# The last chunk routed inside attention's block, with a projection by half precision pairs and weights laid over keys and values

**Profile.** The page is one execution under the profiler, slowest core; times in us unless marked ns, Lnnn a source line. Parts: engine busy times, 40 slices in busy tenths (PEclk is TensorE's granted clock), DMA queues, the critical chain, the costliest instruction groups (busy, mean ns, idle before and its releaser), DMA issues. The chain is left out here.

```text
span 2617.0 us, 51101 instructions
## 1 busy us (share of the span) xinstructions
PE 2180.6 (83%) x19150; PEld 985.8 (38%) x19151; DVE 1874.0 (72%) x2497; ACT 1471.2 (56%) x2047; POOL 649.3 (25%) x750
## 2 busy tenths in 40 slices
PE   3888736899999999999999999999795399999930
PEld 2444422222222222222222222222352299999930
DVE  7777525688989889998999999998452344444456
ACT  1344313567677777777777877778453133333335
POOL 3000023215544352222220000000134133333313
PEclk9898876889899999999999999999786599999965
DMA  2112245133522322411130000010233711111152
GB/s 85 36 62 81 81 97 88 37 93 120 138 79 103 80 95 73 93 61 60 48 77 29 28 16 28 28 38 12 89 101 108 275 48 48 49 48 48 42 193 83
DMA packets 104061, 196.10 MB, mean 75 GB/s; under 512 B 11840, under 2 KB 71744, under 8 KB 101696
## 3 DMA queue, kind: packets, MB, share of 16 engines
q1 hardware_dynamic: 79408, 99.70, 14.0%
q0 software_dynamic: 24464, 93.78, 10.3%
HBM read 91.71 MB, written 101.61 MB: 74 GB/s over the span
## 5 line engine op out<-in xcount | busy, mean ns | idle before, releaser
L952 ACT ACTIVATE a_P<-a_R 128x1024 f32<-128x1024 f32 (+3 forms) x1152 | 1091.3, 954 | 437.0 <-PE a_R L1153 410.9
L1011 DVE TENSOR_REDUCE a_mx<-a_R 128x2 f32<-128x1024 f32 (+1 forms) x1024 | 1187.8, 1204 | 160.5 <-PE a_R L1169 81.4
L1198 PE MATMUL a_O<-a_P,a_V 128*17 128x256 f32 (+4 forms) x8960 | 704.2, 387 | 33.1 <-ACT a_P L952 20.0
L1169 PE MATMUL a_R<-a_K,a_Q 48*128 48x512 f16 (+3 forms) x2304 | 438.3, 377 | 98.1 <-DMA a_V<-v_d 30.6
L1153 PE MATMUL a_R<-a_Q,a_K 49*128 49x512 f16 (+3 forms) x2304 | 440.0, 379 | 18.4 <-DVE a_mx L1011 16.0
L875 POOL TENSOR_SCALAR_AFFINE_SELECT a_P<-a_P 128x256 f32<-128x256 f32 x256 | 104.5, 408 | 1066.0 <-ACT a_P L952 1066.0
L1153 PEld LDWEIGHTS a_R<-a_Q,a_K 49*128 49x128 f16 x2304 | 111.4, 93 | 496.1 <-issue 254.2
L1600 ACT ACTIVATE e_g<-e_H,k_tri 128x256 f32<-128x256 f32 x312 | 130.9, 471 | 264.6 <-PE e_H L1652 264.6
L1198 PEld LDWEIGHTS a_O<-a_P,a_V 128*17 128x17 f32 x8960 | 152.5, 96 | 301.5 <-issue 225.4
L1169 PEld LDWEIGHTS a_R<-a_K,a_Q 48*128 48x128 f16 x2304 | 112.1, 94 | 291.1 <-ACT a_P L952 160.7
L1652 PE MATMUL e_H<-e_xT,W 128*128 128x256 f16 x1872 | 212.5, 274 | 5.1 <-DVE e_xT L1609 5.1
(11 more groups left out here) (256 smaller groups left out, 1690.8 us busy)
## 6 DMA issues: line engine op xcount, KB each, us to landing
places_d<-k_h POOLq DMA_DIRECT2D x45, 780.0 KB, 7.0
k_h<-in_w POOLq DMA_DIRECT2D x16, 1024.0 KB, 6.1
wt_d<-a_parts POOLq DMA_DIRECT2D x16, 1024.0 KB, 4.7
W<-wt_d SPq DMA_DIRECT2D x16, 1024.0 KB, 19.2
e_x<-places_d SPq DMA_DIRECT2D x39, 260.0 KB, 2.7
qk_d<-f_parts SPq DMA_DIRECT2D x8, 1024.0 KB, 5.4
a_Q<-qk_d SPq DMA_DIRECT2D x48, 128.0 KB, 5.2
a_K<-qk_d SPq DMA_DIRECT2D x48, 128.0 KB, 9.7
```

What stands on the lines that cost most here:

```text
L952: act.activation(Pt[:, n % P_SLOTS, :, c0:], R[:, 2 * slot:2 * slot + 2, c0:], ACT.Exp, scale=HD ** -0.5 / (QK_SCALE * QK_SCALE)).then_inc ...
L1011: dve.tensor_reduce(row.rearrange("p (b a t) -> p b a t", b=2, a=2)[:, :, pr, t], R[:, 2 * slot:2 * slot + 2, 0:width], AX.X, ALU.max).the ...
L1169: mm = pe.matmul(R[:, 2 * slot + b, at:at + width], queries(q)[rows, pair, t * P:(t + 1) * P], Kt[rows, pair, kk * CHUNK:kk * CHUNK + widt ...
L1198: mm = pe.matmul(O[h * VW:h * VW + HD + 1, cols], V[:, kk * TPC + j, g * GROUP + h, :], Pt[:, (2 * step + h // 2) % P_SLOTS, h % 2, cols], ...
```

**Timings so far.**

| | before |
|---|---|
| runs, median (lowest to highest) | 2624.5 us (2619.6 to 2624.81) |
| the profiled execution's own time | 2618.78 us |
| its span in the profile | 2617.0 us |
| TensorE busy | 2180.6 us, 83% |
| VectorE busy | 1874.0 us, 72% |
| ScalarE busy | 1471.2 us, 56% |
| GpSimd busy | 649.3 us, 25% |
| granted TensorE clock, mean | 0.906 |

**Reference program.**

```python
scores = jnp.einsum('bhqd,bhkd->bhqk', q, k) / jnp.sqrt(jnp.float32(hd))
scores = jnp.where(causal, scores, jnp.finfo(scores.dtype).min)
attn = jax.nn.softmax(scores, axis=-1)
o = jnp.einsum('bhqk,bhkd->bhqd', attn, v)
o = o.transpose(0, 2, 1, 3).reshape(b, s, d) @ w_o
h = layernorm(x + o, g1, b1)
probs = jax.nn.softmax(h @ wg, axis=-1)
topv, topi = jax.lax.top_k(probs, K)
topv = topv / topv.sum(-1, keepdims=True)
h1 = jax.nn.gelu(jnp.einsum('bsd,edf->ebsf', h, w1) + bb1[:, None, None, :])
y = jnp.einsum('ebsf,efd->ebsd', h1, w2) + bb2[:, None, None, :]
```

**Patch.** The route block is gone. Its work on chunk 7 follows the last unit inside the attention block, as more steps of the same walk, and so do the tile table, the scatters of chunks 5 to 7 and the loads of the weights. For this the weights share one buffer with the keys, values and other tiles of attention; four slabs lie where the last unit reads no keys and are loaded during that unit, the other twelve after it. The loads of scaled outputs are double buffered, and chunks 0 and 1 are both loaded in the last unit but one. For chunk 7 the sums are broadcast straight from the stored outputs and inverted after that, where before they were inverted, stored and loaded again. The out projection takes w_o, times 64, and its input each as a pair of half precision numbers, in three products instead of one in single precision; w_o is split on GpSimd at the start of attention, the input on VectorE in each chunk. The counts and the matrices that sum them are half precision too. The units go in upward order throughout.

```diff
-UNIT_ORDER = [(0, 0), (0, 1), (1, 0), (0, 2), (1, 1), (0, 3), (1, 2), (1, 3)]
-UNIT_ORDER += [(q, g) for q in range(2, CHUNKS) for g in range(GROUPS)]
+UNIT_ORDER = [(q, g) for q in range(CHUNKS) for g in range(GROUPS)]
...
+W_AHEAD = 4
...
+    yield "out", UNITS - 1
+    yield "reciprocal", EARLY
+    yield "norm", EARLY
+    yield "project", (EARLY, 0)
+    yield "project", (EARLY, 1)
+    for what in ("moments", "deviation", "affine", "turnh", "gate", "choose", "count", "place"):
+        yield what, EARLY
+    yield "table", EARLY
...
-        Kt = m.sb("K", [P, PAIRS, S], F16)
+        half = raw.shape[1] // 2
+        Kt = raw[:, 0:half].rearrange("p (a n) -> p a n", a=PAIRS)
+        rest = raw[:, half:2 * half].bitcast(F32)
+        ends = [0]
+        for n in (TILES * HEADS * (HD + 1), P_SLOTS * 2 * CHUNK, 2 * CHUNK, CHUNKS * Z_COLS):
+            ends.append(ends[-1] + n)
+        V, Pt, osb, z = (rest[:, a:b] for a, b in zip(ends, ends[1:]))
+        V = V.rearrange("p (t h d) -> p t h d", t=TILES, h=HEADS)
+        Pt = Pt.rearrange("p (s a n) -> p s a n", s=P_SLOTS, a=2)
+        osb = osb.rearrange("p (a n) -> p a n", a=2)
+        z = z.rearrange("p (q n) -> p q n", q=CHUNKS)
...
+        oS = m.sb("oS", [P, 2, DH, CHUNK], F16)
...
-            def load_early(c):
-
+            def rows_early(c):
                 b = c % 2
-                if c == 0:
-                    sp.wait_ge(s["scores"], at_unit_end(last_unit(EARLY - 1)))
-                    for k in range(2):
-                        sp.wait_ge(slab_out[k], 16 * len(SLABS) // 2)
                 ge(sp, s["proj"], 2 * (c - 1))
                 for k in range(DH):
                     sp.dma_start(oT[:, b, k], oT_d[c, k * (HD // DH):(k + 1) * (HD // DH)]
                                  .rearrange("d h n -> (d h) n")).then_inc(routed[b], 16)
-                sp.wait_ge(s["rz_out"], 16 * (c + 1))
-                ge(sp, s["oN"], c)
-                sp.dma_start(rz, rz_d[c].partition_broadcast(HD // DH)).then_inc(s["rz_in"], 16)
+                ge(sp, s["oN"], c - 1)
+                if c < EARLY:
+                    sp.wait_ge(s["rz_out"], 16 * (c + 1))
+                    sp.dma_start(rz[:, b], rz_d[c].partition_broadcast(HD // DH)).then_inc(routed[b], 16)
+                else:
+                    sp.dma_start(rz[:, b], oT_d[c, HD].partition_broadcast(HD // DH)).then_inc(routed[b], 16)
+
+            def u2_early(c):
+                b = c % 2
                 ge(sp, s["h"], TPC * (c - 1))
                 sp.dma_start(u2[:, b], u2_d.rearrange("(t p) d -> p t d", p=P)[:, c * TPC:(c + 1) * TPC, :])\
-                  .then_inc(routed[b], 16)
+                  .then_inc(u2_in[b], 16)
+
+            def load_weights(e, k):
+                sp.dma_start(slab_of(W, e, k), wt_d[2 * e + k].rearrange("p q (a b) -> p q a b", a=(DH, F // P)[k]))\
+                  .then_inc(s["weights"], 16)
...
                 if u == UNITS - 2:
-                    load_early(0)
-            for c in range(1, EARLY):
-                load_early(c)
+                    sp.wait_ge(s["scores"], at_unit_end(last_unit(EARLY - 1)))
+                    for k in range(2):
+                        sp.wait_ge(slab_out[k], 16 * len(SLABS) // 2)
+                    for c in range(2):
+                        rows_early(c)
+                        u2_early(c)
+            sp.wait_ge(s["scores"], at_unit_end(UNITS - 2))
+            for c in range(2, EARLY):
+                rows_early(c)
+                u2_early(c)
+                if c < 2 + W_AHEAD:
+                    load_weights(c - 2, 0)
+            u2_early(EARLY)
             send_o(UNITS - 1)
-            sp.wait_ge(s["rz_out"], 16 * len(Z_BLOCKS))
             for b in range(2):
                 sp.wait_ge(o_sent[b], 16 * GROUP * UNITS // 2)
+            rows_early(EARLY)
+            sp.wait_ge(s["scores"], at_unit_end(UNITS - 1))
+            sp.wait_ge(s["values"], STEPS_BEFORE[UNITS])
+            for e in range(EXPERTS):
+                for k in range(2):
+                    if k or e >= W_AHEAD:
+                        load_weights(e, k)
+            sp.wait_ge(s["weights"], 16 * 2 * EXPERTS)
...
+            def split_wo():
+
+                pool.wait_ge(s["consts"], CONSTS)
+                pool.tensor_scalar(whole_wo, whole_wo, W_SCALE, None, ALU.mult).then_inc(s["wo_scaled"], 1)
+                pool.wait_ge(s["wo_scaled"], 1)
+                pool.tensor_copy(wo[:, 0], whole_wo).then_inc(s["wo_high"], 1)
+                pool.wait_ge(s["wo_high"], 1)
+                pool.tensor_tensor(wo[:, 1], whole_wo, wo[:, 0], ALU.subtract).then_inc(s["wo_low"], 1)
+
+            split_wo()
...
-            pool.wait_ge(queued["sent"], SCATTERS * SCATTERED)
+            pool.wait_ge(s["scores"], at_unit_end(UNITS - 1))
+            for x, pattern in ((grid, [[0, EXPERTS], [PLACES, TILES]]), (tl, [[1, TILE_SLOTS], [0, EXPERTS]])):
+                pool.iota(x, pattern=pattern, base=0, channel_multiplier=0,
+                          allow_small_or_imprecise_dtypes=True).then_inc(s["grid"], 1)
+            for c in range(SCATTERED, CHUNKS):
+                scatter(c)
+            pool.wait_ge(queued["sent"], SCATTERS * CHUNKS)
...
-                dve.wait_ge(s["rz_in"], 16 * (c + 1))
-                dve.tensor_tensor(oT[:, b], oT[:, b], rz.unsqueeze(1).broadcast_to([P, DH, CHUNK]), ALU.mult)\
+                ge(dve, s["recip"], int(c == EARLY))
+                dve.tensor_tensor(oT[:, b], oT[:, b], rz[:, b].unsqueeze(1).broadcast_to([P, DH, CHUNK]), ALU.mult)\
                    .then_inc(s["oN"], 1)
+                dve.wait_ge(s["oN"], c + 1)
+                ge(dve, s["proj"], 2 * c)
+                dve.tensor_copy(oS[:, 0], oT[:, b]).then_inc(s["oH"], 1)
+                dve.wait_ge(s["oH"], c + 1)
+                dve.tensor_tensor(oS[:, 1], oT[:, b], oS[:, 0], ALU.subtract).then_inc(s["oL"], 1)
+
+            def reciprocal(c):
+                dve.wait_ge(routed[c % 2], INS * (c // 2 + 1))
+                dve.reciprocal(rz[:, c % 2], rz[:, c % 2]).then_inc(s["recip"], 1)
...
-                    dve.tensor_tensor(two, Y[j], two, ALU.add).then_inc(s["a"], 1)
+                    dve.scalar_tensor_tensor(two, Y[j], 1 / W_SCALE, two, ALU.mult, ALU.add).then_inc(s["a"], 1)
...
+            def table():
+                dve.wait_ge(s["grid"], 2)
+                dve.wait_ge(s["counted"], CHUNKS + 1)
+                did("tiles", dve.tensor_copy(tot[:, 0], N[:, 0:EXPERTS]))
...
+                did("tiles", dve.tensor_copy(row_of[:, :], tbase))
...
             def project(c, j):
-                pe.wait_ge(s["oN"], c + 1)
+                pe.wait_ge(s["oL"], c + 1)
+                if c == 0:
+                    pe.wait_ge(s["wo_low"], 1)
                 if j == 0:
                     take(RING - 1, s["a"], 2 * (c + 1))
                 for t in (2 * j, 2 * j + 1):
+                    n = 0
                     for k in range(DH):
-                        mm = pe.matmul(Y[j][:, (t % 2) * D:(t % 2 + 1) * D], oT[:, c % 2, k, t * P:(t + 1) * P],
-                                       wo[:, k, :], start=(k == 0), stop=(k == DH - 1))
+                        for op, wps in ((0, (0, 1)), (1, (0,))):
+                            for wp in wps:
+                                mm = pe.matmul(Y[j][:, (t % 2) * D:(t % 2 + 1) * D], oS[:, op, k, t * P:(t + 1) * P],
+                                               wo[:, wp, k, :], start=(n == 0), stop=(n == 3 * DH - 1))
+                                n += 1
                 mm.then_inc(s["proj"], 1)
...
+                elif what == "table":
+                    pe.wait_ge(s["c2"], C2 * CHUNKS)
+                    pe.matmul(N[:, 0:EXPERTS], one[:, :], past[:, :], start=True, stop=True).then_inc(s["counted"], 1)
...
-def route_phase(nc, queued, ident, rt, oT_d, rz_d, u2_d, places_d, weight, expert_of, expert_f, row_of, W, wt_d):
...
-              "place": m.sb("place", [P, CHUNKS, 2, TPC], U32), "past": m.sb("past", [P, EXPERTS]),
-              "tri": m.sb("tri", [P, P]), "one": m.sb("one", [P, P]), "iota": m.sb("iota", [P, TPC, EXPERTS]),
+              "place": m.sb("place", [P, CHUNKS, 2, TPC], U32), "past": m.sb("past", [P, EXPERTS], F16),
+              "tri": m.sb("tri", [P, P], F16), "one": m.sb("one", [P, P], F16), "iota": m.sb("iota", [P, TPC, EXPERTS]),
...
-        attention_phase(nc, queued, ident, rt, u2_d, w_o, g1, b1, wg, qk_d, v_d, oT_d, rz_d, places_d, w1, w2, wt_d)
-        with nc.sbuf_tensor("W1", [P, 2, EXPERTS * DH, F], F16) as W1, \
-             nc.sbuf_tensor("W2", [P, 2, EXPERTS * FB, D], F16) as W2:
-            route_phase(nc, queued, ident, rt, oT_d, rz_d, u2_d, places_d, weight, expert_of, expert_f, row_of,
-                        (W1, W2), wt_d)
-            expert_phase(nc, queued, ident, rt, (W1, W2), places_d, bb1, bb2, expert_of, expert_f, row_of, ys_d)
+        with nc.sbuf_tensor("raw", [P, 2 * PAIRS * S], F16) as raw:
```

(88 more changed lines are left out.)

211 lines of the change are left out of this document (4 added, 207 removed).

**Outcome.** Faster: a run takes 1.6% less time than it did.

The changed kernel takes 2578.34 us (2574.22 to 2581.09), against 2622.7 us for the kernel before on the same chip. The ratio is 0.9836, with a 95% interval from 0.9819 to 0.9853, so the gain is clear of the noise. The profiled execution has a span of 2571.8 us, 45.2 less than before.

What follows compares the result with a forecast made beforehand. Bound first by TensorE in attention's last unit, then by a serial tail. Tail -18, TensorE's products -15, wait for loads -9, weight's split and small units +3: -39 us, so 2585 us, between 2564 and 2606.

Steps and rivals of the forecast that it cites:

- the two places where the time goes: TensorE in attention's last unit, routing chunks 0 to 6, then the serial tail of 76.3 us to the experts' first load.
- The wait for chunk 1's loads: Last unit: the projection's 9.3 us wait for the normalisation, itself waiting 13.6 us for loads, goes: 9 us less.
- TensorE's shorter products: Last unit: projection from 5.6 to 2.7 us a chunk, counting below 6.9 us; about 25 us off TensorE, 15 let through.
- The tail: Last output's store to the experts' first load: from 76.3 to 58 us, 18 less, without block boundary and reciprocals' DRAM trip.
- the first term: Start of the tail: loads landed about 9 us after the last output's store, an estimate.
- The other terms: Tail after the loads: reciprocal 3, product and split 3.5, projection 3, 20.8 less 1.5, scatters 10, landing 2, boundary 8 us.
- The front: Start of attention: weight's split on busy GpSimd, and small units losing their interleaving, cost 3 us.
- The way to a slower result: Small units stall 30 us, VectorE keeps the last unit's period, scatters follow twelve weight loads: 2632 us; slower had chance 0.04.

**Why the prediction was right, and where its sizes were off.**

The forecast was 2585 us, in a range of 2564 to 2606, and 39 us less; measured were 2578.34 us, 44 us less. Right were the two places where the time goes and the reasons for it. That the sum came so close is in part luck: in the profile the last unit gave 5 us more than forecast and the front 7 us more, while the tail gave 5 us less. The chance of 0.92 went to a faster kernel; it is faster clear of the noise, by 1.6%, where the forecast amounted to 1.5%, so whoever calls less than 2% the same would call both the same. The main cause is TensorE's work and its one long wait in attention's last unit, where the routing of seven chunks is packed: the unit fell from 150.65 to 121.24 us, 29.4 of the 45.2 us by which the profiled span fell. With the projection and the counts put back to single precision and chunk 1's loads put back behind the previous unit's store, all else as changed, the unit took 149.05 us again and the kernel's ratio to the one before was 0.9936 instead of 0.9836. The second cause is the tail from the last store to the experts' first load, 13.3 us shorter.

**The wait for chunk 1's loads, forecast at 9 us.** Right. Before, TensorE stood 8.9 us idle ahead of the projection, which waited for a normalisation whose operands were queued behind the previous unit's output. After the change that wait is 0.0. Putting back these loads alone brought 9.6 us of it back and made the unit 10.5 us longer.

**TensorE's shorter products, forecast at 25 us, 15 of them let through.** Right in kind, but both sizes were off, and they partly made up for each other: TensorE's busy time in the unit fell by 19.6 us and not 25, and all of it came out of the unit and not 15 of 25. The counts put back alone made the unit 12.5 us longer, the projection alone 7.7, which adds to 20.2. So the two were also sized the wrong way round. The prediction gave the projection 2.9 us a chunk for seven chunks, some 20 us. It took the busy time of the experts' products divided by their count, 0.113 us, from a stretch where the granted clock is at its full level (0.99 from 2075 to 2500 us), and set this against a mean of single precision products at both levels. In the unit, after the change, the first half of a chunk's projection ran at the lower level of 1.2 GHz in five of the six chunks, wholly or nearly, and the second half at 2.4 GHz in all. TensorE had stood idle 1.3 to 2.5 us for the exponentials shortly before each first half, but so it had in the one chunk that ran at 2.4 GHz, 1.55 us; what decides is not shown. Halves that ran at one level:

| half of a chunk's projection (us) | at 1.2 GHz | at 2.4 GHz |
|---|---|---|
| single precision | 3.78 | 1.99 |
| half precision pairs | 2.74 | 1.49 |

So a chunk takes 4.0 us (24.0 / 6) and not 2.7, and the projection saves 9.3 us on six chunks (33.3 with single precision in the changed kernel). Like for like the ratio is 1.38 at the lower level and 1.34 at the upper (granted clocks of 0.50 and 1.00 inside the halves). The Trainium skill, page "FP8 and Floating Point Precision", section "TensorE Precision Notes", counts four passes through the array for true single precision; three half precision products in place of four passes would give, as an estimate from that, 1.33, and this trace agrees, with its 1.38 and 1.34. The counts, for which the prediction's 25 us leave some 5, saved 9.2 us of TensorE's time (13.4 to 4.2 us): they are one product in place of each single precision one, not three. With them back in single precision the unit's mean granted clock was 0.83 instead of 0.85, and the projection's and the values' products grew by 2.3 us. VectorE's 11.6 us of splitting in the unit did not hold it up: that engine was busy 83.9 of 121.2 us.

**The tail, forecast 18 us shorter, from 76.3 to 58 us.** Measured 63.0 us, 13.3 shorter. The step that failed is the first term, the way of the last outputs through DRAM: forecast at 9 us from the store until the reloaded operands are there, measured at 15.6. The four stores of 34 KB each were issued in 1.6 us, and the queue then waited 8.0 us for them to land before it could load them back; the loads took 1.5 us to issue and 4.5 to land. The other terms were close, measured beside forecast: reciprocal 3.35 (3), product and split 3.4 (3.5), first projection 2.85 (3), first sum to first scatter 20.2 (19.3), scatters 10.3 (10), landing and block boundary 7.3 (10). The Trainium skill, page "DMA: Bandwidth & Descriptors", section "Anatomy of one DMA — SWDGE (gpsimd) path", puts the fixed part of a transfer at about 2 us, most of it for the receipt of the write; it adds that this "can cause a surprisingly long delay especially when the write target is HBM". The section speaks of the path through GpSimd, and this store went from SyncE's queue. The 8.0 us are not that first figure, and the trace does not point to the receipt: in the kernel before, where no scatter was issued beside the store, its 0.14 MB moved for nearly all of the wait, at a mean of 20 GB/s from 1995.5 to 2002.5 us, with a DMA share of 0.06, what one of the 16 engines would make. The weights later moved at 410 GB/s. Most of the term that was too small is thus slow moving of the stores' pieces.

The prediction also took the routing of chunk 7 for what ended the tail before. It was the weights: sixteen slabs issued 21.35 us after the last store kept the DMA engines at 410 to 417 GB/s from 2026 to 2056 us, and SyncE waited 17.8 us for them at the end, until 12 us after the last scatter was issued at 2055.18 us. With no slab loaded during the last unit and all else as changed, the tail took 68.7 us and the weights still ended it: 7.5 us shorter than before, since the slabs were issued 9.6 us sooner, with 2.2 us lost again between their landing and the experts' first load. With four slabs moved into the last unit it took 63.0, 5.75 us less again, and there routing sets the end. So the tail's gain rests on the weights' room over keys and values nearly as much as on their earlier issue behind the last unit.

The removed boundary saved next to nothing on routing's own way. From the last store to the first reload the queue needed 12.4 us before, with the boundary in it, and 9.6 after; but from there to the reciprocal it took 3.4 us before, where 64 columns of sums were waited for, and 6.0 after, where the outputs were waited for too. The reciprocal thus started 15.8 us after the store before, and 15.6 after. What became shorter is the way from the reciprocal to the first residual sum, 14.9 us with the trip through DRAM before and 9.6 without it. No run undoes the boundary or that trip alone.

**The front, forecast 3 us slower.** The step that failed here is the charge for the weight's split on GpSimd and for the small units in upward order. Measured was 4.5 us faster in the one profile of the changed kernel, of which 1 us lies ahead of attention's first load; the cause is open. The split was feared to stand ahead of the first units, where GpSimd was busy. It ran from 407.95 to 411.39 us, and GpSimd, after issuing one load, waited 8.5 us for ScalarE, so the split held up no exponentials there; and with the split and the old unit order the stretch from attention's first load to the ninth store took 225.4 us, against 225.5 before. The upward order showed 222.0 us in this profile, but 218.6 to 226.5 us in six profiles of kernels with that order. That it earns some 4 us fits most of them and is not shown.

**The way to a slower result.** For 2632 us the prediction asked for three things: a stall of 30 us in the small units at the front, VectorE's extra passes keeping the last unit as long as before, and scatters held up by the weights' loads. None came: the front took 222.0 us against 225.5 before, the last unit was 29.4 us shorter with VectorE busy for 83.9 of its 121.2 us, and the scatters were issued 1.3 to 1.6 us apart beside the loads, against 1.3 us without them.

**What to carry to other kernels.**

When work is packed into the last stretch of a stage that has no slack on one engine, take what each group of that engine's products costs from the trace and not from its size: the counts, products of 24 and 32 columns in single precision, took 13.4 us in the last unit here, and changing their type made the unit 12.5 us shorter, where changing that of the large projection made it 7.7 us shorter. Compare two forms of a product at the same granted clock, since a mean over both levels hides the ratio. Before a tail is rebuilt term by term, look at which wait ended it: before the change it was the weights' transfers, and what counted was how early they could be issued.

**What the runs showed of the hardware that was not expected.**

A store of four pieces of 34 KB to DRAM took 8.0 us after its issue until the next load could start, 8.5 us in the kernel without early slabs and 6.8 us before, where no scatter was issued beside it. Before, the data moved at 20 GB/s for nearly all of that time, at a DMA share of 0.06, about one engine's worth out of 16. Whether the scatters make the difference was not tried.

The same instructions do not always take the same time: the front of attention, from its first load to the ninth unit's store, lasted 218.6 to 226.5 us in six profiles that differ little or not at all there, while the 22 units that follow took 1240.5 to 1243.0 us. In the slice from 525 to 550 us the granted clock was 1.00 in the changed kernel and 0.78 in the one with the longest front; why is not shown.

A reciprocal of 512 columns took 3.35 us on VectorE, where a product over 1024 columns took 1.23.
